# Causal mask inside VectorE's maximum, rotary sum on GpSimd, reciprocals in pairs

## The edit

The mask matmul goes away. VectorE's maximum becomes one fused instruction that adds a table of 0 and 1e30 terms (`below`, its last 128 columns hold the triangle), scales by -1, writes the negated masked scores back to PSUM and reduces by minimum; the exponential then takes scale -1. A semaphore increment stands ahead of each fused instruction. The reciprocal is taken once for two tiles, after the second one's exponential. The rotary sum moves from VectorE to GpSimd, right behind the sine part, and in GpSimd's unit the late rotary job (slot B) now comes before the normalisation of tile 0.

```diff
-        ins = split_product(pe, bank[:, 0:w], q, (k[0][:, 0:w], k[1][:, 0:w]), True, mask is None)
-        if mask is not None:
-            ins = pe.matmul(bank[:, t * P:(t + 1) * P], mask[0], mask[1], start=False, stop=True, skip_group_check=True)
-        ins.then_inc(self.scored.sem, 1)
+        split_product(pe, bank[:, 0:w], q, (k[0][:, 0:w], k[1][:, 0:w]), True, True).then_inc(self.scored.sem, 1)
 
     def maximum(self, dve, u, par, t):
         dve.wait_ge(self.scored.sem, self.scored.at(4 * u + t + 1))
-        dve.tensor_reduce(self.negmax[:, 4 * par + t:4 * par + t + 1], self.S[t % 2][:, 0:self.used(t)], AX_X, ALU.max,
-                          negate=True).then_inc(self.maxed.sem, 1)
+        negmax, part = self.negmax[:, 4 * par + t:4 * par + t + 1], self.S[t % 2][:, 0:self.used(t)]
+        if self.causal:
+            dve.sem_inc(self.masking.sem, 1)
+            dve.tensor_tensor_reduce(out=part, in0=part, in1=self.below[:, SEQ - self.used(t):SEQ], scale=-1.0,
+                                     scalar=BIG, op0=ALU.add, op1=ALU.min, accum_out=negmax).then_inc(self.maxed.sem, 1)
+        else:
+            dve.tensor_reduce(negmax, part, AX_X, ALU.max, negate=True).then_inc(self.maxed.sem, 1)
 
     def exp(self, act, u, par, t, bias=None):
...
-                       accum_out=self.rowsum[:, n]).then_inc(self.exped.sem, 1)
+                       scale=-1.0 if self.causal else 1.0, accum_out=self.rowsum[:, n]).then_inc(self.exped.sem, 1)
 
     def invert(self, dve, u, par, t):
+        if t % 2 == 0:
+            return
         dve.wait_ge(self.exped.sem, self.exped.at(4 * u + t + 1))
-        n = slice(4 * par + t, 4 * par + t + 1)
+        n = slice(4 * par + t - 1, 4 * par + t + 1)
         dve.reciprocal(self.rinv[:, n], self.rowsum[:, n]).then_inc(self.inverted.sem, 1)
 
     def normalise(self, pool, u, par, t):
-        pool.wait_ge(self.inverted.sem, self.inverted.at(4 * u + t + 1))
+        pool.wait_ge(self.inverted.sem, self.inverted.at(2 * u + t // 2 + 1))
...
-        def job_dve_full(dve, job, g, before=False):
...
-            dve.tensor_tensor(full[:, :], part_cos[:, :], part_sin[:, :], ALU.add).then_inc(full_done.sem, 1)
...
             pool.tensor_tensor(part_sin[:, :], swapped[:, :], (ksin if job[1] == "k" else sin)[:, :], ALU.mult
                                ).then_inc(sin_done.sem, 1)
+            pool.wait_ge(sin_done.sem, sin_done.at(n + 1))
+            pool.wait_ge(cos_done.sem, cos_done.at(n + 1))
+            pool.wait_ge(r_lo_done.sem, r_lo_done.at(n))
+            pool.tensor_tensor(full[:, :], part_cos[:, :], part_sin[:, :], ALU.add).then_inc(full_done.sem, 1)
...
                     for t in range(QT):
-                        if u + 1 < GQA_UNITS or not last:
-                            a.normalise(pool, 16 * g + u + 1, (u + 1) % 2, t)
                         if t == 0 and missing < 2:
                             for job in jobs_of(up, "B", last):
                                 job_pool(pool, job, gp)
+                        if u + 1 < GQA_UNITS or not last:
+                            a.normalise(pool, 16 * g + u + 1, (u + 1) % 2, t)
```

More of the change, by code:

```diff
@@ L10 @@
 F32R = mybir.dt.float32r
-BF16 = mybir.dt.bfloat16
 ALU = mybir.AluOpType
@@ L24 @@
 THETA = 10000.0
+BIG = 3e38
 class Count:
@@ L202, with __init__ @@
 class Attention:
-    def __init__(self, c, ctx, name, causal):
-        self.c, self.causal = c, causal
+    def __init__(self, c, ctx, name, causal, below=None):
+        self.c, self.causal, self.below = c, causal, below
         sb = lambda n, s, dt=F32: c.sb(ctx, f"{name}_{n}", s, dt)
@@ L228, in __init__ @@
         self.cleared = sem("cleared")
+        self.masking = sem("masking")
     def width(self, t):
@@ L235, in used, with scores @@
         return P * (t + 1) if self.causal else SEQ
-    def scores(self, pe, u, par, t, q, k, mask=None):
+    def scores(self, pe, u, par, t, q, k):
         e = 4 * u + t
@@ L922, in __init__ @@
         self.kcos, self.ksin = sb("kcos", [P, SEQ]), sb("ksin", [P, SEQ])
-        self.eye16, self.mask16 = sb("eye16", [P, P], BF16), sb("mask16", [P, P], BF16)
+        self.below = sb("below", [P, SEQ])
         self.wq_raw = [sb(f"wq_raw{n}", [P, KT, P]) for n in range(4)]
@@ L936, in load @@
         sp.dma_start(self.wk_raw[:, :, :], self.cols("L0_ffn_Wk", 0)).then_inc(self.wk_in.sem, 16)
-        for dst, src in ((self.kcos, "gqa_kcos"), (self.ksin, "gqa_ksin"), (self.eye16, "eye16"),
-                         (self.mask16, "mask16"), (self.cos, "gqa_cos"), (self.sin, "gqa_sin")):
+        for dst, src in ((self.kcos, "gqa_kcos"), (self.ksin, "gqa_ksin"), (self.below, "below"),
+                         (self.cos, "gqa_cos"), (self.sin, "gqa_sin")):
             sp.dma_start(dst[:, :], c.dram[src]).then_inc(self.tables.sem, 16)
@@ L973, in gqa_phase @@
         sem = lambda n, k=0: c.sem(ctx, f"{name}_{n}", k)
-        a = Attention(c, ctx, name, causal=True)
+        a = Attention(c, ctx, name, True, first.below)
         X = c.ps(ctx, f"{name}_X")
         acc = [c.ps(ctx, f"{name}_acc{n}") for n in range(2)]
-        cos, sin, kcos, ksin, eye16, mask16 = first.cos, first.sin, first.kcos, first.ksin, first.eye16, first.mask16
+        cos, sin, kcos, ksin = first.cos, first.sin, first.kcos, first.ksin
         wq_raw, wo_raw, wk_raw, wv_raw = first.wq_raw, first.wo_raw, first.wk_raw, first.wv_raw
@@ L1179, in scores @@
             a.scores(pe, 16 * gg + v, v % 2, t, (q_hi[v % 4][:, t * P:(t + 1) * P], q_lo[v % 4][:, t * P:(t + 1) * P]),
-                     (k_hi[:, b * SEQ:(b + 1) * SEQ], k_lo[:, b * SEQ:(b + 1) * SEQ]), (eye16[:, :], mask16[:, :]))
+                     (k_hi[:, b * SEQ:(b + 1) * SEQ], k_lo[:, b * SEQ:(b + 1) * SEQ]))
         def before(g, u, n):
@@ L1263, in _ @@
                 out_done.open(pe)
-                pe.wait_ge(tables.sem, tables.at(96))
+                pe.wait_ge(tables.sem, tables.at(80))
                 pe.wait_ge(a.cleared.sem, a.cleared.at(4))
@@ L1352, in _ @@
                 a.open(dve, "dve")
-                for s in (cos_done, full_done, r_lo_done, flushed):
+                for s in (cos_done, r_lo_done, flushed):
                     s.open(dve)
                 a.clear_unseen(dve)
-                dve.wait_ge(tables.sem, tables.at(96))
+                dve.wait_ge(tables.sem, tables.at(80))
                 for job in FIRST[:-1]:
                     job_dve_cos(dve, job, 0, True)
-                    job_dve_full(dve, job, 0, True)
                     job_dve_lo(dve, job, 0, True)
@@ L1365, in _ @@
                         job_dve_cos(dve, FIRST[-1], 0, True)
-                job_dve_full(dve, FIRST[-1], 0, True)
                 job_dve_lo(dve, FIRST[-1], 0, True)
@@ L1386, in unit @@
                                     job_dve_lo(dve, job, gp)
-                                for job in jobs_of(up, "B", last):
-                                    job_dve_full(dve, job, gp)
                             for job in jobs_of(u, "A", last):
@@ L1394, in unit @@
                                     job_dve_lo(dve, job, gp)
-                        if t == (2 if jobs_of(u, "B", last) else 3):
-                            for job in jobs_of(u, "A", last):
-                                job_dve_full(dve, job, g)
                         if t == 3:
@@ L1409, in _ @@
             def _(pool):
-                for s in (sin_done, wq_lo_done, wo_lo_done, v_lo_done):
+                for s in (sin_done, full_done, wq_lo_done, wo_lo_done, v_lo_done):
                     s.open(pool)
-                pool.wait_ge(tables.sem, tables.at(96))
+                pool.wait_ge(tables.sem, tables.at(80))
                 wk_lo_split(pool, 0)
@@ L1822, in mha_phase @@
         sem = lambda n, k=0: c.sem(ctx, f"{name}_{n}", k)
-        a = Attention(c, ctx, name, causal=True)
+        below = sb("below", [P, SEQ])
+        a = Attention(c, ctx, name, True, below)
         X = [c.ps(ctx, f"{name}_X{n}") for n in range(3)]
         acc = X[1:3]
-        eye16, mask16 = sb("eye16", [P, P], BF16), sb("mask16", [P, P], BF16)
         w_raw = a.prob[0][:, :, :].rearrange("p a b -> p (a b)").rearrange("p (k m) -> p k m", k=KT)
@@ L1894, in scores @@
                      (qk_hi[rows, q, t * P:(t + 1) * P], qk_lo[rows, q, t * P:(t + 1) * P]),
-                     (qk_hi[rows, k, :], qk_lo[rows, k, :]), (eye16[:, :], mask16[:, :]))
+                     (qk_hi[rows, k, :], qk_lo[rows, k, :]))
         def values(pe, b, h, kts):
@@ L1933, in _ @@
                 sp.dma_start(wo[:, :, :], c.dram["mha_wo"].rearrange("(k p) m -> p k m", p=P)).then_inc(loaded.sem, 16)
-                sp.dma_start(eye16[:, :], c.dram["eye16"]).then_inc(loaded.sem, 16)
-                sp.dma_start(mask16[:, :], c.dram["mask16"]).then_inc(loaded.sem, 16)
+                sp.dma_start(below[:, :], c.dram["below"]).then_inc(loaded.sem, 16)
             @block.tensor
@@ L1947, in _ @@
```

(8 more changed lines are left out.)

## The computation

```python
# grouped-query block: 32 query heads, 4 key heads, width 128
q = _rope(q, pos); k = _rope(k, pos)                 # x1*cos - x2*sin, x1*sin + x2*cos
scores = jnp.einsum('bqhd,bkhd->bhqk', q, k) / jnp.sqrt(jnp.float32(HD))
scores = jnp.where(causal[None, None], scores, jnp.float32(-1000000000.0))
attn = jax.nn.softmax(scores, axis=-1)
o = jnp.einsum('bhqk,bkhd->bqhd', attn, v).reshape(B, S, NH * HD) @ Wo
# multi-head attention
att = jnp.einsum('bhtd,bhsd->bhts', q, k) / jnp.sqrt(jnp.asarray(hd, x.dtype))
att = att + jnp.triu(jnp.full((T, T), neg, dtype=att.dtype), k=1)
w = jax.nn.softmax(att, axis=-1)
```

## The kernel as it stood

| | |
|---|---|
| median of three runs | 2792.73 us (2791.89 to 2794.61) |
| profiled execution, span | 2789.5 us |
| PE busy | 2492.5 us (89%), 14664 matmuls |
| PEld busy | 2080.2 us (75%) |
| DVE busy | 1888.9 us (68%), 4001 instructions |
| ACT busy | 1517.3 us (54%), 3747 instructions |
| POOL busy | 1313.9 us (47%), 1354 instructions |

### Profiler output for the unedited kernel

How to read it: one execution, slowest core, us unless ns; L and a number is a source line. 1 busy time by engine, 2 the same in 40 slices (tenths; PEclk the granted TensorE clock), 3 DMA queues, 4 the chain that set the end, 5 groups by cost and what they waited for, 6 DMA issues and landing times. The chain is left out here.

```text
span 2789.5 us, 53429 instructions
## 1 busy us (share of the span) xinstructions
PE 2492.5 (89%) x14664; PEld 2080.2 (75%) x14664; DVE 1888.9 (68%) x4001; ACT 1517.3 (54%) x3747; POOL 1313.9 (47%) x1354
## 2 busy tenths in 40 slices
PE   5999999589899999879996999869989899969998
PEld 2788888468778887668885676657877777858887
DVE  5788888567777777645555556657777777745555
ACT  2566666366667676533332545456767676723333
POOL 2666666256556575322323333245756566513332
PEclk8999999799999999989998798879999999979999
DMA  1000000100000000023331000000000000013332
GB/s 33 13 9 12 10 11 9 49 22 11 10 24 13 20 14 1 13 83 107 109 111 39 1 2 0 28 25 20 17 19 18 19 15 3 1 38 111 111 106 88
DMA packets 103927, 93.98 MB, mean 34 GB/s; under 512 B 12274, under 2 KB 93474, under 8 KB 103716
## 3 DMA queue, kind: packets, MB, share of 16 engines
q1 hardware_dynamic: 103716, 91.49, 10.6%
HBM read 90.14 MB, written 1.32 MB: 33 GB/s over the span
## 5 line engine op out<-in xcount | busy, mean ns | idle before, releaser
L273 POOL TENSOR_TENSOR f0g_prob<-f0g_prob,f0g_rinv 128x128 f32<-128x128 f32 (+3 forms) x256 | 218.2, 852 | 207.3 <-DVE f0g_rinv L266 207.2
L273 POOL TENSOR_TENSOR f1g_prob<-f1g_prob,f1g_rinv 128x128 f32<-128x128 f32 (+3 forms) x256 | 217.7, 850 | 207.7 <-DVE f1g_rinv L266 207.7
L260 ACT ACTIVATE f1g_prob<-f1g_S,f1g_negmax 128x128 f32<-128x128 f32 (+3 forms) x256 | 136.0, 531 | 135.3 <-DVE f1g_negmax L250 135.1
L260 ACT ACTIVATE f0g_prob<-f0g_S,f0g_negmax 128x128 f32<-128x128 f32 (+3 forms) x256 | 136.0, 531 | 135.1 <-DVE f0g_negmax L250 134.9
L1676 POOL TENSOR_TENSOR f1e_scaled<-f1e_gate,f1e_weight 128x512 f32<-128x512 f32 x66 | 85.1, 1290 | 240.2 <-ACT f1e_gate L1663 237.3
L1676 POOL TENSOR_TENSOR f0e_scaled<-f0e_gate,f0e_weight 128x512 f32<-128x512 f32 x66 | 85.1, 1290 | 240.1 <-ACT f0e_gate L1663 237.2
L273 POOL TENSOR_TENSOR a_prob<-a_prob,a_rinv 128x512 f32<-128x512 f32 x128 | 133.1, 1040 | 130.7 <-DVE a_rinv L266 127.9
L298 DVE TENSOR_TENSOR f1g_pt_lo<-f1g_T,f1g_pt_hi 128x128 fp32r<-128x128 f32 (+3 forms) x256 | 123.6, 483 | 65.8 <-ACT f1g_pt_hi L292 65.5
L298 DVE TENSOR_TENSOR f0g_pt_lo<-f0g_T,f0g_pt_hi 128x128 fp32r<-128x128 f32 (+3 forms) x256 | 123.6, 483 | 65.5 <-ACT f0g_pt_hi L292 65.2
L273 POOL TENSOR_TENSOR b_prob<-b_prob,b_rinv 128x128 f32<-128x128 f32 (+3 forms) x128 | 91.7, 719 | 136.0 <-DVE b_rinv L266 135.9
L292 ACT CAST f0g_pt_hi<-f0g_T 128x128 fp32r<-128x128 f32 (+3 forms) x256 | 109.7, 429 | 53.4 <-PE f0g_T L280 49.7
(11 more groups left out here) (425 smaller groups left out, 9753.6 us busy)
## 6 DMA issues: line engine op xcount, KB each, us to landing
f0e_weight<-w_table SPq DMA_DIRECT2D x33, 512.0 KB, 3.6
f1e_weight<-w_table SPq DMA_DIRECT2D x33, 512.0 KB, 3.6
f0g_wq_raw<-in_L_ffn_Wq SPq DMA_DIRECT2D x32, 128.0 KB, 2.3
f0g_wo_raw<-in_L_ffn_Wo SPq DMA_DIRECT2D x32, 128.0 KB, 2.1
f0m_raw<-in_L_ffn_Wg SPq DMA_DIRECT2D x32, 128.0 KB, 2.1
f0m_raw<-in_L_ffn_Wu SPq DMA_DIRECT2D x32, 128.0 KB, 2.2
f0m_raw<-in_L_ffn_Wd SPq DMA_DIRECT2D x32, 128.0 KB, 2.2
f1g_wq_raw<-in_L_ffn_Wq SPq DMA_DIRECT2D x32, 128.0 KB, 2.3
```

The source lines that it names most:

```text
L260: act.activation(self.prob[par][:, t, 0:self.used(t)], self.S[t % 2][:, 0:self.used(t)], ACT.Exp, bias=bias[:, n], accum_out=self.rowsum[: ...
L273: pool.tensor_tensor(part, part, self.rinv[:, n].broadcast_to([P, w]), ALU.mult).then_inc(self.normed.sem, 1)
```

## Measured

| | before | after |
|---|---|---|
| median of four runs | 2792.74 us | 2914.21 us (2907.98 to 2919.5) |
| profiled execution, span | 2789.5 us | 2906.2 us |

The account below looks back on a forecast made before the run. The prediction took TensorE to bound the causal phases: 40 us saved on the mask, minus 4 at phase heads, minus about 5 of uncovered waits, is 31 us saved, giving 2762 us, 8 in 10 between 2740 and 2790.

Parts of the forecast that it names:

- half of its reciprocals: VectorE in causal phases: half of its reciprocals go away, a saving off the path, given no size of its own.
- The price of the mask in TensorE's stream: TensorE, causal phases: each mask matmul costs about 0.06 to 0.065 us, not 0.23; 640 of them make 38 to 42 us.
- the only bound of the causal phases: Grouped-query phase: TensorE bounds it, busy 277.8 of 300 us, so what counts is what leaves its stream.
- the 0.1 us that the prediction allowed: VectorE's fused maximum: about the old reduce's length (688 ns), perhaps 0.1 us more for reading the result out.
- work beside the path: VectorE, busy 228 of 300 us: losing the rotary sum (804 ns a unit) and half its reciprocals counts as off the path.
- the strongest risk: Fused instruction takes 1.4 us, or packed GpSimd delays rotary sums and ScalarE: near 2830 us; slower given 0.12.
- the 46 of the forecast: GpSimd, grouped-query window: the added sum, 1.29 us a unit over 36 units, takes 46 us, from 184 to about 230.
- the 31 of the forecast: Whole kernel: 40 us from the mask, minus 4 at phase heads, minus about 5 for uncovered waits, saves 31 us.

## Review

### Why the prediction was wrong

**The main cause is the reciprocals in pairs in the unmasked phase, which the prediction booked as a saving off the path.** It read every row from a causal phase, counted "half of its reciprocals" as time that VectorE saves, and never asked who waits for a reciprocal. In the unmasked phase GpSimd does: its queue runs in order, normalise score tile 2, then the low part of a later unit's rotated queries, then normalise tile 3. With tile 2's reciprocal taken together with tile 3's, GpSimd stood idle for 2.13 us in one unit of the trace, and the low part of the queries, whose inputs were ready 2.8 us before it started, waited behind it; TensorE's wait for them grew from 16.6 to 85.1 us over the phase, and the phase from 433.6 to 573.9 us. The runs settle it. With single reciprocals in that phase alone the changed kernel took 2767.3 us instead of 2914.2; the pairs in that phase alone, put into the kernel before, made it 2935.0 (one run) instead of 2792.7. Moving the queries' low part ahead of that normalisation, pairs kept, took the kernel to 2808.0 us, so most of the loss comes from the place in the queue and not from the later normalisation itself.

**The wait cost nearly twice its length, by the clock.** In the phase's inner window TensorE's idle time grew by 74 us and its busy time, for the same matmuls, by 61 us at a granted clock of 0.85 instead of 0.99. After one wait of 3.04 us the 512-column matmuls started 0.42 us apart instead of 0.23 for some 3.5 us: 1.2 instead of 2.4 GHz. The Trainium skill ("TensorE: Matmul & The Clock Gate", section "What's actually happening") says that a gate lets through only part of the clock's pulses according to how busy TensorE has lately been; the trace agrees, with 85.1 us of waits beside a clock of 0.85, and 15.3 us beside 0.98 once the pairs were out.

**The price of the mask in TensorE's stream was right, its worth was not.** The prediction sized it at 0.06 us a tile, 38 to 42 us in all, and took TensorE as the only bound of the causal phases. The stream did get shorter by 0.06 to 0.07 us a tile, and TensorE got 15 and 18 us of busy time back in the two grouped-query phases of the changed kernel (555.9 to 540.8 us, 555.1 to 537.0), but its idle time there grew by 11 and 8. Alone, the fused mask gave back 8 and 13 us of busy time there, added 27 and 31 us of idle time, and made the kernel 31 us slower. The length of the fused instruction was as forecast, 692 ns at 512 keys, and the read-out of 140 ns was near the 0.1 us that the prediction allowed; the failing step was to book both beside the path, and the fused instruction's start, 0.16 us later behind its scores than the reduce's, was not foreseen. The maximum was ready 0.16 us later than before, although a matmul ahead of it was gone, and the subtraction behind it in VectorE's queue ended 0.5 us later (3.1 instead of 2.6 us behind the last product with the values): TensorE's wait for that part of the output rose from 6.5 to 25.9 us in the first grouped-query phase.

**What was called off the path was the gain.** VectorE's load was put down as work beside the path because it was busy for only 228 of 300 us where TensorE had 278. With the mask left on TensorE, moving the rotary sum to GpSimd and pairing the causal reciprocals gave 25 us; beside the fused mask they gave 57 (38 for the sum, 19 for the pairs, of which 9 lie in the multi-head phase, whose time varied by 10 us at the same code). The queue shows why: in the first grouped-query phase of the kernel before, VectorE's subtraction for the output started more than 0.1 us after its input was ready in 46 of 61 units; with the sum moved and the mask left on TensorE it did so in 4. TensorE's wait for it was 6.5 us before, 25.9 with the fused mask alone, 9.1 with the sum moved as well, and 1.4 with the causal pairs besides. GpSimd, which had been named as the strongest risk together with the fused instruction's length, bore the addition: its sums took 45 of 300 us, near the 46 of the forecast. It was busy for 214 us, and no grouped-query phase lost time. So the 26 us that remain without the fault are near the 31 of the forecast by luck: beside VectorE's relief the mask gave nothing (2767.3 us with the fused mask, 2767.8 with the mask matmul, and 5 and 3 us lost in the two grouped-query phases), and the relief gave all.

What stays open: of the 29 us that the unmasked phase kept losing with the queue reordered, 16 are waits for another GpSimd result behind the same normalisation, and 11 are longer busy time of TensorE for nearly the same matmuls at a clock of 0.97 instead of 0.98; the rest was not traced. GpSimd's own reordering (the late rotary job ahead of the normalisation of tile 0) was never run without the moved sum, so its share of the 38 us is not known. Why the multi-head phase was granted a clock of 0.84 in one run and 0.88 in others, with the same code and the same 8.7 us of idle time, is open as well. Why the fused instruction starts 0.16 us later after its scores than a reduce does was not tried either; a semaphore increment stands ahead of it in VectorE's queue, but no run took that away alone.

### What to carry to other kernels

Merging two small instructions into one delays the first result to the time of the second. Before the saving is counted, list who waits for it in every phase that shares the code, and what stands behind that waiter in its own in-order queue. An engine that is busy for three quarters of a window can still hold the busiest one, by the place of a result in its queue: price a move by the waits that end at that result, and try each part of a change alone.

### What the runs showed of the hardware

The fused maximum is two instructions on VectorE, the main one (692 ns at 512 keys) and a read of its accumulator (140 ns), and it started 0.20 us after the last matmul's modelled end where a reduce started after 0.04. The Trainium skill ("VectorE: DVE Perf Modes", section "Two Vector instructions with no wait between them") states that an op that also writes out its accumulator is two instructions; the trace agrees, and adds the 140 ns.

GpSimd's normalisation of 128x512 took 1406 ns on average between 800 and 1100 us before the change and 1040 ns after it. The mean mixes two cases. In the first grouped-query phase of the kernel before, 47 of these normalisations began within 0.1 us after VectorE's rotary sum, which has two inputs in SBUF, and took 1.52 us; the 16 that met no such sum took 1.04 us. Where a normalisation (of 128x384) had begun first, it kept its 0.83 us and the sum took 1.3 us instead of 0.69, in all 13 cases. So the one that began later was the one that got longer, and the 804 ns of the sum in the rows before are a mean of 0.69 and 1.3 us too. With the fused mask alone the normalisation's mean stayed at 1378 ns; with the sum moved to GpSimd it was 1040 to 1043 in every run. So part of what GpSimd took on, 1289 ns a unit, it got back.

The multi-head phase took 245.0 us at a granted clock of 0.88 in the changed kernel and 255.2 us at 0.84 with GpSimd's queue reordered in another phase. TensorE's idle time in it was 8.7 us both times: a phase's time can move by 10 us with the clock alone, so a part worth less than that is not read from such a phase.
